# The experts' stage written out as straight code instead of loops of eight duos

## The edit

Every loop of the experts' stage is written out, so that the number of the duo is a constant of the program on each engine. SyncE loads rows and down weights in one plain order of duos. GpSimd's increment of a semaphore that nothing waits for is left out with its loop. The expert numbers are still read into registers at run time. No tile, buffer, DMA or arithmetic instruction is added or taken away.

```diff
-        def alone(eng):
-
-            eng.sem_inc(passed, 1)
-
@@ SyncE
-            for u in range(NG - AHEAD):
-                load_rows(0, u + AHEAD)
-                load_down(0, u)
-            with sp.Fori(1, DUOS // NG) as rnd:
-                for u in range(NG):
-                    load_rows(rnd, u)
-                    if u < AHEAD:
-                        load_down(rnd - 1, u + NG - AHEAD)
-                    else:
-                        load_down(rnd, u - AHEAD)
-            for u in range(NG - AHEAD, NG):
-                load_down(DUOS // NG - 1, u)
+            for duo in range(DUOS):
+                if duo + AHEAD < DUOS:
+                    load_rows((duo + AHEAD) // NG, (duo + AHEAD) % NG)
+                load_down(duo // NG, duo % NG)
@@ GpSimd
-            with pool.Fori(0, DUOS // NG) as rnd:
+            for rnd in range(DUOS // NG):
                 for u in range(2 * NG):
                     pool.wait_ge(yb_ready, rnd * (2 * NG) + (u + 1))
-                    alone(pool)
@@ duos: VectorE, ScalarE and TensorE
-    for u in range(NG):
-        beat(at(0, u))
-    with eng.Fori(1, DUOS // NG) as rounds:
+    for rounds in range(DUOS // NG):
         for u in range(NG):
             beat(at(rounds, u))
     for u in range(2):
```

## The program it belongs to

```python
router_probs = softmax(x @ gate_weight.T)
top_v, top_i = jax.lax.top_k(router_probs, 4)
top_v = top_v / jnp.clip(top_v.sum(axis=-1, keepdims=True), 1e-12)
combine = jnp.zeros((T, E)).at[jnp.arange(T)[:, None], top_i].add(top_v)
def body(acc, expert):
    w1, w2, we = expert                      # w1: 192 x 256, w2: 256 x 96
    gate, up = jnp.split(x @ w1.T, 2, axis=-1)
    h = jax.nn.silu(gate) * up @ w2.T
    return (acc + h * we[:, None], None)
```

## Where the time went without the edit

| what | before |
|---|---|
| median of 3 runs | 440.12 us (438.33 to 447.4) |
| the profiled execution: its time, its span | 442.69 us, 440.8 us |
| instructions in the span | 14,224 |
| busy: TensorE, VectorE, ScalarE, GpSimd | 85%, 69%, 59%, 55% |
| experts' stage | about 242.6 to 406.7 us |
| in the stage, 268.3 to 374 us: granted clock, DMA share | 1.00, 0.84 to 0.89 |
| POOL DMA_INDIRECT of results, L488 | x96, mean 983 ns |
| instruction fetches over the whole span (q8 and q14) | 48 packets, 0.61 MB |
| the chain of waits over the span | PE 30%, SyncE's queue 21%, VectorE 14%, issue 12% |

### Profiler output for the unedited kernel

One profiled execution on the slowest core, in us unless ns is written; L12 is line 12 of the kernel. 1 busy time (PEld: TensorE's weight loads), 2 busy tenths in 40 slices (PEclk: granted clock), 3 DMA queues, 4 the chain that ended last, 5 costly groups with the idle time before them and its releaser, 6 DMA issues.

```text
span 440.8 us, 14224 instructions
## 1 busy us (share of the span) xinstructions
PE 373.7 (85%) x4230; PEld 281.6 (64%) x4230; DVE 305.4 (69%) x1113; ACT 259.0 (59%) x775; POOL 240.7 (55%) x318
## 2 busy tenths in 40 slices
PE   7899999899999899989756999999998999999000
PEld 6677777677767677767645776656666766665000
DVE  4765799779999899989981665555555555554197
ACT  5565775756766767765230777666666777676000
POOL 3653346666766777865464166555555556566200
PEclk9999999689999999999987999999999999999555
DMA  7999955445544411112122799888988888775599
GB/s 182 346 336 337 326 187 191 151 161 199 181 152 158 153 57 54 40 40 75 50 73 76 229 288 276 248 238 272 279 260 260 259 249 227 212 203 146 186 413 354
DMA packets 68160, 89.52 MB, mean 203 GB/s; under 512 B 10741, under 2 KB 60680, under 8 KB 67088
## 3 DMA queue, kind: packets, MB, share of 16 engines
q1 hardware_dynamic: 54944, 64.69, 48.7%
q0 software_dynamic: 7680, 16.93, 10.5%
q10 hardware_dynamic: 5488, 7.28, 4.5%
HBM read 57.07 MB, written 35.98 MB: 211 GB/s over the span
## 4 chain that ended last, share of the span: by engine, by line
PE 30%; SPq 21%; DVE 14%; issue 12%; POOL 9%; DMA 9%; ACT 3%; POOLq 0%; ACTq 0%
PE bank L1081 23%; SPq L375 12%; DMA rows_d<-rows,slot_i 5%; SPq L364 4%; PE bank L1090 4%; POOL rows_d L432 3%; SPq L287 3%; PE bank L1118 3%; DVE gu_sb L1057 2%; POOL shared L428 2%; DMA gu_sb<-res_d 2%; POOL shared L424 1%; DVE gu_sb L1065 1%; DVE shared L790 1%; DVE gu_sb L1061 1%
## 5 line engine op out<-in xcount | busy, mean ns | idle before, releaser
L1081 PE MATMUL bank<-shared 128*64 128x18 f32 (+2 forms) x2304 | 150.4, 293 | 0.1
L488 POOL DMA_INDIRECT res_d<-shared x96 | 94.4, 983 | 78.0 <-ACT shared L672 61.8
L1081 PEld LDWEIGHTS bank<-shared 128*64 128x64 f32 (+1 forms) x2304 | 106.3, 137 | 32.1 <-issue 22.1
L432 POOL DMA_INDIRECT rows_d<-rows,slot_i x64 | 63.5, 992 | 37.9 <-DVE slot_i L920 21.8
L1023 DVE COPY shared<-bank 128x256 f32<-128x256 f32 x96 | 36.2, 419 | 45.3 <-PE bank L1090 42.0
L658 ACT COPY shared<-gu_sb 128x384 f32 x96 | 48.4, 506 | 28.1 <-DMA ids<-rows_d 14.1
L1090 PE MATMUL bank<-const,shared 128*128 128x128 f32 x288 | 51.9, 289 | 12.0 <-DMA shared<-rows_d 7.7
L507 ACT ACTIVATE shared<-bank 128x512 f32<-128x512 f32 x64 | 38.5, 602 | 32.2 <-PE bank L1118 32.0
L1035 DVE SCALAR_TENSOR_TENSOR hid<-bank,shared,silu 128x96 f32<-128x96 f32 x96 | 30.1, 314 | 37.1 <-ACT silu L665 32.4
L784 DVE TENSOR_REDUCE mx<-bank 128x8 f32<-128x512 f32 x64 | 43.7, 683 | 16.7 <-PE bank L1081 16.7
L1090 PEld LDWEIGHTS bank<-const,shared 128*128 128x128 f32 x288 | 30.8, 142 | 33.5 <-issue 30.9
(11 more groups left out here) (168 smaller groups left out, 592.6 us busy)
## 6 DMA issues: line engine op xcount, KB each, us to landing
shared<-in_w SPq DMA_DIRECT2D x192, 96.0 KB
rows_d<-blank SPq DMA_DIRECT2D x8, 1560.0 KB, 14.8
shared<-rows_d SPq DMA_DIRECT2D x48, 260.0 KB, 3.7
gu_sb<-in_gu SPq DMA_DIRECT2D x8, 1536.0 KB
gu_sb<-res_d SPq DMA_DIRECT2D x8, 512.0 KB, 11.9
gu_sb<-res_d ACTq DMA_DIRECT2D x8, 512.0 KB, 12.2
out<-gu_sb ACTq DMA_DIRECT2D x8, 256.0 KB, 8.5
x_all<-in_x SPq DMA_DIRECT2D x1, 1792.0 KB, 9.4
```

The costliest lines, as they stand in the source:

```text
L432: g.indirect_dma_start(rows_d, bass.IndirectOffsetOnAxis(ap=slot_i[:, q, k:k + 1], axis=0), rows[:, q, k, :], None).then_inc(scattered[q], 16)
L488: g.indirect_dma_start(res_d, bass.IndirectOffsetOnAxis(ap=xb[:, u // 2, u % 2, COL_DEST:COL_DEST + 1].bitcast(I32), axis=0), yb[:, u % NB ...
L1081: return t.matmul(out, lhsT, rhs, start=start, stop=stop)
```

## On the chip

The edit saved 1.6% of the run time.

Over 10 runs each, in turns with the kernel before on the same chips, the changed kernel took 435.51 us (430.42 to 443.82) and the kernel before 444.41 us (438.33 to 453.97). The ratio, in which disturbed runs are left out, is 0.984 with a 95% interval of 0.978 to 0.990: 1.6% faster. From the first median of 440.12 us the ratio alone would give 433.1 us; the ten runs of before had a higher median than its first three.

The account below looks back on a forecast made before the run. SyncE's loop was taken to bound the experts' stage, then TensorE at 3.12 us a beat: 11.3 us gained, about 2 us taken back, so 440.1 - 9.3 gives about 431 us, range 427 to 438 us.

Parts of the forecast that it names:

- What bounds the stage before: Experts' stage, duos 6 to 47: SyncE's register work in its loop sets 3.40 us a beat; its step 3.29 against 2.85 us.
- the constant waits: SyncE's queue in straight code: waits that the first round lacks, adding a bit to the step of about 2.85 us.
- What bounds it afterwards: Experts' stage once straight: TensorE becomes the bound at 3.12 us a beat, 41 beats taking 127.9 us.
- SyncE's new pace: SyncE's queue after the change: about 3.0 to 3.15 us a duo on average, level with TensorE's 3.12 us.
- What was taken back: Experts' stage: about 2 us deducted from the gain, for a queue with nearly no slack and DMA engines near 94% busy.
- the 11.3 us: Duos 6 to 47: gain before deductions, 41 beats going from 139.2 us to 127.9 us.
- hiccups: SyncE's queue: occasional delays, about 0.5 us for the one seen in the straight first round.
- The way to the other side: Experts' stage: fetching straight code for five engines stalls each beat about 0.5 us, pace 3.6 us, kernel about 449 us.
- The sum: Whole kernel: 440.1 - 9.3 gives about 431 us, with nothing changed before or behind the experts' stage.
- the three outcomes: Whole kernel: faster by over 2% 0.52, within 2% 0.40, slower by over 2% 0.08.

## Looking back

### Why the prediction was right

The main cause of the gain is SyncE's loop. With that loop alone written out, and all others kept, duos 6 to 47 took 128.3 us instead of 139.2 us and the kernel 431.85 us, a ratio of 0.973 to the kernel before. With that loop alone put back into the changed kernel they took 144.0 us, and the kernel was slower than before the change, 448.96 us and a ratio of 1.014.

**What bounds the stage before.** The prediction said that SyncE's queue sets the pace, by register work between DMA issues, at a clean step (one duo's row load and four weight loads, none of them stretched) of 3.29 us against 2.85 us in straight code. This held: the clean step of the changed kernel is 2.81 us, so that the constant waits, for which the prediction had added a bit, cost nothing that shows. What comes on top of the clean step is the same 0.19 us a duo in either form of SyncE's code (3.47 - 3.28 before, 3.01 - 2.82 with SyncE alone straight), so the difference of the means is that of the clean steps, and that is register work. The turns of the loop are not free: three of the four steps over a turn took 3.8 to 3.9 us (the fourth, with other stretches in it, 4.8 us) where a clean step took 3.3 us, which is about 0.07 us a duo, but straight code lost as much to long issues and reads. The trace shows the instructions: a clean step has 20 in the loop and 15 in straight code, and the five more are register instructions, two at the row load, one at the read of the expert numbers and two at the waits. Putting a single 0.3 us read into each duo of the straight code, with no loop anywhere, took all of the gain back (447.58 us, 1.012).

**What bounds it afterwards.** The prediction said TensorE at 3.12 us a beat. Its beats after duo 15 are 3.12 us, and 128.7 us for 41 of them is 0.8 us over 41 x 3.12. With SyncE alone straight, SyncE loaded rows every 3.01 us and loaded the last duo's 9.6 us before their use, against 5.6 us in the changed kernel and 3.1 us before, and TensorE went no faster than 3.12 us.

**SyncE's new pace.** From row load to row load 3.0 to 3.15 us was forecast, "level" with TensorE; 3.12 us was measured in the first trace of the changed kernel and 3.09 us in the second.

**What was taken back.** About 2 us of the 11.3 us were held back for hiccups and for DMA at 94% busy. The DMA engines came to 0.95 busy and 291 GB/s, and cost nothing that shows: with SyncE alone straight they stood at 0.97 and 300 GB/s over 50 us in which TensorE was busy throughout. Hiccups cost TensorE 0.8 us from duo 6 on and, with a late row load that held it ahead of duo 6, 1.5 us from duo 2 on. This term was mis-sized: about 2 us were held back, and 0.8 to 1.5 us were lost.

**The way to the other side.** Fetches of straight code were named as the danger, at 0.5 us in each beat. They are real but smaller and fall on SyncE: issues of up to 1.3 us that go away when TensorE's code loops (longest 0.57 us between 291 and 391 us). The five issues of a duo took 1.88 us on average in the changed kernel, against 1.72 us with SyncE alone straight, so they cost under 0.2 us a beat. In the changed kernel this comes to little, since it fits into what SyncE had won; where SyncE still has its loop, straight code on the others made duos 6 to 47 longer by 144.0 - 139.2 = 4.8 us (one trace of each).

**The sum.** 9.3 us were forecast, from 440.1 to 431 us. The profiled spans differ by 8.6 us (9.8 us gained from duo 2 on, less 1.2 us by which the stage happened to begin later), the ratio gives 0.016 x 440.1 = 7.0 us with an interval of 4.3 to 9.8 us, and the median was 435.51 us, inside the range of 427 to 438 us. The point is 4.5 us too low. The ten runs of the kernel before had a median of 444.41 us, 4.3 us above the first three, and 8.9 us above the changed kernel's; the forecast of the gain holds within the interval, its base was a sample of three. The likeliest of the three outcomes, faster by over 2%, had been given 0.52; the measured 1.6% falls into the next one, within 2%, which had 0.40, and the interval of 1.0 to 2.2% does not decide between them. A second comparison of the same two kernels, of fewer runs, gave 0.973 (0.960 to 0.985).

### What to carry to other kernels

Compare a loop's step with the same step in a straight first round, clean step with clean step, on each queue that issues DMAs: register work shows as gaps between issues of the same length, and it costs time only on the engine that sets the pace. Write out that engine's loop alone. Straight code on the others gave nothing here that can be told from noise (431.85 us with SyncE alone straight, 435.51 and 432.45 us with all straight), and beside it the row loads on SyncE's queue were 0.1 us farther apart (3.56 against 3.47 us with SyncE in its loop, 3.12 against 3.01 us with SyncE straight).

### What the runs showed of the hardware that was not expected

An instruction fetch of one engine coincides with a stall on another. These fetches are packets on the queues q8 and q14, and SyncE's stall is a DMA issue that takes longer than usual. Between 291 and 391 us the longest of SyncE's 96 KB weight-load issues was 358 ns with TensorE and all others looping, 574 ns with TensorE alone looping, and 1,303 and 1,311 ns in two traces with all straight, at a median of 317 ns throughout. With the longest ones come packets on q8, one about every 12 us or four duos, and they stop when TensorE loops. The kernel before has the same as long as it fetches: q8 packets start at 264.2, 275.4 and 289.5 us, and issues of 0.94, 1.38 and 1.08 us at 264.7, 276.0 and 289.8 us. The smaller q14 packets go with smaller stretches: with TensorE alone looping the three issues of over 0.5 us between 291 and 391 us, 0.51 to 0.57 us long, each begin within 0.2 us of one. Why a fetch and a long DMA issue come together was not tried.

The q8 packets carry 0.57 MB / 35 = 16.3 KB each, and those on q14 0.27 MB / 33 = 8.2 KB. The Trainium skill, Advanced Engine Details and Errata, section ISA Cache, gives a cache line of 16 KB, 256 instructions; the q8 packets of this case agree with it, and those on q14 are half of it.

TensorE's beat did not stretch with DMA engines 0.95 to 0.97 busy, at a granted clock of 1.00: it stayed at 3.12 us, and the last duo's rows were loaded 5.6 and 9.6 us ahead of their use.
